# Second attention as one chain of eight heads, with other stages' work beside it

### Which function is being tuned?

```python
h = layernorm(x) * (1 + ca) + sa
x = x + ga * attention1(h)                       # 16 heads, DK 64, one K and V, not causal
h = layernorm(x) * (1 + cb) + sb                 # input of the second part, y below
q, k, v = split(rmsnorm(y, ln1) @ wqkv.T); q, k = rope(q), rope(k)
scores = q @ k.T * 8 ** -0.5                     # 16 heads of 8, 4 query heads share a key head
probs = softmax(where(causal, scores, lowest))
y = y + (probs @ v) @ wo
h = rmsnorm(y, ln2)
topw, topi = top_k(softmax(h @ gate.T), 2); topw = topw / sum(topw)
out = sum over 8 experts of (silu(h @ w1.T) * (h @ w3.T)) @ w2.T * weight_of_expert
x = x + gb * (y + out)
```

### What does the change do?

The eight heads (four of each batch) run as one chain of 96 steps. Head J has beside it the maxima of head J+1, also across the batches; the first 16 of head 0's 48 pieces are done ahead of the chain, its other 32 in steps 0 to 3 of head 0 and the 48 of head 1 in steps 4 to 11. The query stack, the transposes and the copies are done by halves of 512 tokens, through the bank XP in place of MX. P gets two more buffers, and the weighted sum of a step comes two steps later. Keys of the two batches have own buffers. The last projection, residual and norm of the first attention, four q/k/v projections, the turning of batch 1's keys, and the output projection, norm and router of batch 0 are put at given steps of the chain (BESIDE); those of batch 1 are put between the matmuls of batch 0's experts (LATER). The mean of squares and the Newton steps of the two late norms move to GpSimd.

```diff
+HEADS = B * HPG
+FSTEPS = 3 * HALF
+BESIDE = {(0, 0): [("out_b", 3, 0)], (0, 1): [("qkv", 4, 0)], (0, 2): [("qa", 1, 0)], (0, 3): [("qb", 0, 1)],
+          (0, 5): [("qa", 1, 1)], (0, 7): [("qb", 1, 0)], (0, 8): [("qkv", 5, 0)], (0, 9): [("qa", 2, 0)],
+          (0, 10): [("turn", 3, 0)], (1, 9): [("norm3", 3, 0)], (1, 10): [("qkv", 6, 0)], (1, 11): [("qkv", 7, 0)],
+          (2, 9): [("kt", 1, 0)], (2, 10): [("kt", 1, 1)],
+          (4, 5): [("aot", 0, 0)], (4, 7): [("wo2", 0, 0)], (4, 9): [("aot", 0, 1)], (4, 10): [("wo2", 0, 1)],
+          (5, 5): [("h4", 0, 0)], (5, 7): [("h4", 0, 1)], (5, 9): [("router", 0, 0)]}
+for J in range(HEADS):
+    BESIDE[J, 6] = [("out", J, 0)]
...
+LATER = {(0, 1): [("aot", 1, 0)], (0, 3): [("wo2", 1, 0)], (1, 1): [("aot", 1, 1)], (1, 3): [("wo2", 1, 1)],
+         (3, 1): [("h4", 1, 0)], (3, 3): [("h4", 1, 1)], (4, 1): [("router", 1, 0)]}
...
+def maxima_beside(J, step):
+    if J == 0:
+        return pieces(0, 16 + 8 * step, 24 + 8 * step) if step < 4 else pieces(1, 6 * step - 24, 6 * step - 18)
+    return pieces(J + 1, 4 * step, 4 * step + 4) if J + 1 < HEADS else []
...
+        KT = [[QHL[:, 2 * g:2 * g + 2, :].rearrange("p a q -> p (a q)") for g in range(NG)],
+              [x[:, :] for x in (KK[0], KK[1], KL[0], KL[1])]]
+        PX = [P[:, 0, :, :], P[:, 1, :, :], AT[:, 1, 0:NG, :], AT[:, 1, NG:2 * NG, :]]
...
+            def max_pieces(some):
+                for n, t, g, masked, k0, w in some:
...
+                    if n >= 2:
+                        pe.wait_ge(s["m2red"], n - 1)
+                    mm(MX[:, n % 2, 0:w], QTA[:, t * 128:(t + 1) * 128], KT[J // HPG][g][:, k0:k0 + w],
+                       start=True, stop=True).then_inc(s["m2"], 1)
...
+            for J in range(HEADS):
+                b = J // HPG
+                for step in range(FSTEPS):
...
+                    some = maxima_beside(J, step)
+                    for hh in range(2):
+                        n = J * ST2 + 2 * step + hh
+                        if n >= 2:
+                            pe.wait_ge(s["exp2"], n - 1)
...
+                        for g in (2 * hh, 2 * hh + 1):
+                            ins = mm(SC[:, n % 2, g % 2, off:CH], KT[b][g][:, kt * 128:(kt + 1) * 128],
+                                     QTB[J % 2][:, c * CH + off:(c + 1) * CH], start=True, stop=True)
+                        ins.then_inc(s["main2"], 1)
+                        half = len(some) // 2
+                        max_pieces(some[half * hh:half * hh + half])
+                    for event in BESIDE.get((J, step), []):
+                        taken(*in_xp)
+                        beside(*event)
+                        in_xp = event
+                    if step >= 2:
+                        weigh2(J, step - 2)
+                    elif J:
+                        weigh2(J - 1, PV2 + step - 2)
```

More of the change, by code:

```diff
@@ L46 @@
         FRONT[16 + 8 * part] = ("qkv", 2 * part)
+HEADS = B * HPG
[3 more added lines that the diff above has]
+          (0, 10): [("turn", 3, 0)], (1, 9): [("norm3", 3, 0)], (1, 10): [("qkv", 6, 0)], (1, 11): [("qkv", 7, 0)],
[3 rows of a table added]
+for J in range(HEADS):
+    BESIDE[J, 6] = [("out", J, 0)]
+    if J:
+        BESIDE[J, 0] = [("qb", J, 1)]
+        BESIDE[J, 3] = [("out", J - 1, 1)]
+        if J + 1 < HEADS:
+            BESIDE[J, 2] = [("qa", J + 1, 1)]
+            BESIDE[J, 4] = [("qb", J + 1, 0)]
+        if J + 2 < HEADS:
+            BESIDE[J, 8] = [("qa", J + 2, 0)]
+LATER = {(0, 1): [("aot", 1, 0)], (0, 3): [("wo2", 1, 0)], (1, 1): [("aot", 1, 1)], (1, 3): [("wo2", 1, 1)],
+         (3, 1): [("h4", 1, 0)], (3, 3): [("h4", 1, 1)], (4, 1): [("router", 1, 0)]}
+STACK = {(0, 0): (1, 0), (0, 4): (1, 1), (0, 8): (2, 0)}
+JOIN = {(0, 3): (0, 1), (0, 6): (1, 0), (0, 11): (1, 1)}
+for J in range(1, HEADS - 1):
+    STACK[J, 1] = (J + 1, 1)
+    if J + 2 < HEADS:
+        STACK[J, 6] = (J + 2, 0)
+    JOIN[J, 3] = (J + 1, 0)
+    JOIN[J, 11] = (J + 1, 1)
 class Chain:
@@ L63, in rows, with pieces @@
     return off, CH - off
-def item(t, g, piece):
-    return 4 * t + g if t < 4 else 16 + 8 * (t - 4) + 2 * g + piece
-def pieces(step):
+def pieces(J, start, end):
     every = []
@@ L76, in pieces @@
             every.append((t, g, 1, CH * (t // 4), (t % 4 + 1) * 128))
-    return every if step is None else every[5 * (step - 2):5 * (step - 1)] if step >= 2 else []
+    return [(J * ITEMS + i, *every[i]) for i in range(start, end)]
+def maxima_beside(J, step):
+    if J == 0:
+        return pieces(0, 16 + 8 * step, 24 + 8 * step) if step < 4 else pieces(1, 6 * step - 24, 6 * step - 18)
+    return pieces(J + 1, 4 * step, 4 * step + 4) if J + 1 < HEADS else []
 def build(nc, a_x, Wq, bq, Wk, bk, Wv, bv, Wo, bo, ln1, ln2, wqkv, wo, gate, w13, w2, cin, wmod, rope, out):
@@ L347, in beside @@
                     rope_sum(U // 4 - 4 + kt // 4)
+                if (U, kt) == (29, 6):
+                    pool.wait_ge(s["opb"], 3)
+                    pool.memset(late[:, 3, :], 0.0).then_inc(s["ksz"], 1)
             for U in range(UNITS):
@@ L359, in _ @@
                     beside(U, kt)
[L361 to L381, removed]
+            pool.wait_ge(s["main"], UNITS * STEPS)
@@ new lines, in _ @@
+            for x in KT[1]:
+                pool.memset(x.bitcast(F32), 0.0).then_inc(s["kz1"], 1)
+            for J in range(HEADS):
+                for c in range(NC):
+                    for kt in range(4 * c, 4 * c + 4):
+                        pvi = 4 * c + kt
+                        off, _ = rows(c, kt)
+                        for hh in range(2):
+                            pool.wait_ge(s["exp2"], J * ST2 + 2 * pvi + hh + 1)
+                            blk = PX[pvi % 4][:, 2 * hh:2 * hh + 2, off:off + 128]
+                            pool.affine_select(out=blk, in_=blk, compare_op=ALU.is_ge, fill=0.0, base=0,
+                                               pattern=[[0, 2], [1, 128]], channel_multiplier=-1).then_inc(s["tri2"], 1)
+                        if (J, pvi) == (0, 3):
+                            rope_sum(4)
+                        if (J, pvi) == (0, 10):
+                            rope_sum(5)
+                        if (J, pvi) == (0, 11):
+                            spread(6, HALF)
+                        if (J, pvi) == (1, 2):
+                            newton(9, HALF, True)
+                        if (J, pvi) == (1, 3):
+                            shift(3)
+                            spread_rms(4, HALF)
+                            newton(10, HALF, False)
+                        if (J, pvi) == (1, 11):
+                            rope_sum(6)
+                            rope_sum(7)
+                        if (J, pvi) == (4, 11):
+                            spread_rms(6, NT)
+                        if (J, pvi) == (5, 2):
+                            newton(11, NT, False)
@@ L504, in _ @@
                 exps(U, 3)
+                if U == UNITS - 1:
+                    act.wait_ge(s["kT"], 2)
+                    act.wait_ge(s["ktz"], 2)
+                    keys_turned(0, 0, MX[:, 0, :])
                 part = U // 8 - 1
@@ L531, in _ @@
                     norm3(part)
+            act.wait_ge(s["ktz"], 4)
+            keys_turned(0, 1, MX[:, 1, :])
             inverse(UNITS - 1)
[L534 to L605, removed]
-                    act.wait_ge(s["h4T"], 2 * b + c + 1)
-                    act.activation(HT[:, c * CH:(c + 1) * CH], MX[:, c, :], ACT.Copy, scale=lns[:, 1:2]).then_inc(s["h4Tc"], 1)
@@ new lines, in _, with beside @@
+            q_turned(0, 0, MX[:, 0, :])
+            out_a(3)
+            q_turned(0, 1, MX[:, 1, :])
+            q_with_max(0, 0, MX[:, 0, :])
+            def beside(kind, n, c):
+                if kind == "qa":
+                    q_turned(n, c, XP[:, :])
+                if kind == "qb":
+                    q_with_max(n, c, XP[:, :])
+                if kind == "norm3":
+                    turned3(n)
+                if kind == "kt":
+                    act.wait_ge(s["kz1"], 4)
+                    act.wait_ge(s["kT"], 2 * n + c + 1)
+                    keys_turned(n, c, XP[:, :])
+                if kind == "aot":
+                    act.wait_ge(s["aoT"], 2 * n + c + 1)
+                    act.activation(AOT[:, c * CH:(c + 1) * CH], XP[:, :], ACT.Copy).then_inc(s["aoTc"], 1)
+                if kind == "h4":
+                    act.wait_ge(s["h4T"], 2 * n + c + 1)
+                    act.activation(HT[n][:, c * CH:(c + 1) * CH], XP[:, :], ACT.Copy, scale=lns[:, 1:2]).then_inc(s["h4Tc"], 1)
@@ new lines, in squares4, with norm4 @@
+            def squares4(b, c):
+                act.wait_ge(s["h2b"], 2 * b + c + 1)
+                for t in range(HALF):
+                    ins = act.activation(XN[:, c, t, :], H2[b][:, c * HALF + t, :], ACT.Square,
+                                         accum_out=SS[:, c * HALF + t:c * HALF + t + 1])
+                ins.then_inc(s["ss"], 1)
```

(250 more changed lines are left out.)

361 lines of the change are left out of this document (128 added, 233 removed).

### What did one profiled run look like?

How to read it: one execution, slowest core, us unless ns; L and a number is a source line. 1 busy time by engine, 2 the same in 40 slices (tenths; PEclk the granted TensorE clock), 3 DMA queues, 4 the chain that set the end, 5 groups by cost and what they waited for, 6 DMA issues and landing times.

```text
span 1355.9 us, 17965 instructions
## 1 busy us (share of the span) xinstructions
PE 1232.0 (91%) x6616; PEld 650.8 (48%) x6616; DVE 770.3 (57%) x1542; ACT 605.8 (45%) x856; POOL 616.1 (45%) x442
## 2 busy tenths in 40 slices
PE   6899999999999999999995798987997698987997
PEld 3455544454444544444543444443565444443664
DVE  7676665666565765657622765560455756660455
ACT  2355654446544555444562344455322155456321
POOL 1588886779886898868892111111000011111000
PEclk8799999999999999999996899998899689999899
DMA  5000000000000000000000000000000000000000
GB/s 178 1 1 1 1 1 1 1 2 1 1 1 2 1 1 1 1 1 1 1 1 1 0 1 1 1 1 0 1 0 12 5 1 1 1 1 1 1 0 16
DMA packets 9335, 8.34 MB, mean 6 GB/s; under 512 B 3104, under 2 KB 8736, under 8 KB 8992
## 3 DMA queue, kind: packets, MB, share of 16 engines
q1 hardware_dynamic: 9248, 7.19, 1.7%
HBM read 6.01 MB, written 1.05 MB: 5 GB/s over the span
## 4 chain that ended last, share of the span: by engine, by line
PE 78%; DVE 9%; issue 4%; ACT 4%; POOL 3%; DMA 0%; SPq 0%; DVEq 0%; POOLq 0%; ACTq 0%
PE SC L1133 17%; PE PV L1144 16%; PE MX L1107 6%; PE PV L1267 5%; PE MX L1245 5%; PE SC L1311 4%; PE MX L1377 4%; PE SC L1366 4%; PE SC L1367 4%; DVE M L873 3%; POOL TS L358 3%; PE XP L1023 2%; PE XP L1090 2%; PE XP L1151 2%; PE MX L1231 2%
## 5 line engine op out<-in xcount | busy, mean ns | idle before, releaser
L358 POOL TENSOR_TENSOR TS<-TS,P 128x1024 f32<-128x1024 f32 x192 | 456.6, 2378 | 82.9 <-ACT P L455 61.5
L742 DVE TENSOR_REDUCE MC<-MX 128x2 f32<-128x1024 f32 x246 | 301.3, 1225 | 166.7 <-PE MX L1107 164.9
L455 ACT ACTIVATE P<-SC 128x1024 f32<-128x1024 f32 x256 | 248.8, 1023 | 200.9 <-PE SC L1133 199.7
L1144 PE MATMUL PV<-P,V 128*64 128x512 f32 x1024 | 246.2, 602 | 0.0
L377 POOL TENSOR_SCALAR_AFFINE_SELECT P<-P 128x256 f32<-128x256 f32 x128 | 51.8, 406 | 410.1 <-ACT P L574 409.3
L574 ACT ACTIVATE P<-SC 128x1024 f32<-128x1024 f32 (+1 forms) x192 | 148.8, 810 | 110.4 <-PE SC L1311 110.2
L1133 PE MATMUL SC<-QHL,KK 64*128 64x512 f32 x1024 | 165.3, 400 | 0.0
L870 DVE CUSTOM_DVE_ANT_0 TS<-MX,tri 128x128 f32<-128x128 f32 (+3 forms) x214 | 100.5, 484 | 81.5 <-PE MX L1245 78.3
L1245 PE MATMUL MX<-QHL,MWB 128*128 128x512 f32 (+3 forms) x320 | 117.6, 416 | 17.6 <-DVE M L873 9.5
L1144 PEld LDWEIGHTS PV<-P,V 128*64 128x64 f32 x1024 | 64.9, 136 | 118.6 <-issue 91.0
L1107 PE MATMUL MX<-KK,QHL 64*128 64x512 f32 x492 | 112.6, 453 | 4.4 <-DVE MC L742 3.5
(11 more groups left out here) (209 smaller groups left out, 1403.6 us busy)
## 6 DMA issues: line engine op xcount, KB each, us to landing
W13T<-in_L_ffn_w SPq DMA_DIRECT2D x1, 2048.0 KB, 8.1
X<-in_L_attn_x SPq DMA_DIRECT2D x2, 512.0 KB, 5.5
W2T<-in_L_ffn_w SPq DMA_DIRECT2D x1, 1024.0 KB, 9.9
MWB<-MR SPq DMA_DIRECT2D x64, 2.0 KB
out<-AT SPq DMA_DIRECT2D x4, 256.0 KB, 2.3
wqs<-in_L_attn_Wq SPq DMA_DIRECT2D x1, 512.0 KB, 4.2
wos<-in_L_attn_Wo SPq DMA_DIRECT2D x1, 512.0 KB, 5.3
AT<-in_L_wmod SPq DMA_DIRECT2D x1, 384.0 KB, 4.3
```

What stands on the lines that cost most here:

```text
L358: pool.tensor_tensor(TS[:, U % 2, :], TS[:, U % 2, :], buf1(kt), ALU.add).then_inc(s["sum"], 1)
L455: act.activation(buf1(kt), SCW[:, kt % 2, :], ACT.Exp, scale=DK ** -0.5).then_inc(s["exp"], 1)
L742: dve.tensor_reduce(MC[:, i % 2, :, i // 2], place(T, i), AX_X, ALU.max).then_inc(s["mred"], 1)
L1144: ins = mm(PV[64 * h:64 * h + 64, :], V1[b][:, kt, :], buf1(kt)[:, h * CH:(h + 1) * CH], start=(kt == 0), stop=(kt == NT - 1))
```

### How fast was the old version?

| what | before |
|---|---|
| median time of three runs | 1351.02 us |
| the profiled execution's own time | 1357.65 us |
| its span in the trace | 1355.9 us |
| TensorE busy | 1232.0 us (91%) |
| VectorE, ScalarE, GpSimd busy | 57%, 45%, 45% |
| experts of batch 0, of batch 1 | 962 to 1045 us, 1266 to 1349 us |
| reduction of a piece of 512 scores (L873, mean) | 689 ns |
| score, piece and weighting matmuls (L1311, L1245, L1267, means) | 400 to 520 ns |

### What was predicted before the run?

TensorE was taken to bound the steady part of the second attention, but not the gaps between heads. Gaps, front and head 0 gave minus 88, side work and experts plus 24, buffers and pieces minus 24: about 1263 us, range 1235 to 1292.

### What happened to the run time?

New time over old: 0.9689, so faster.

The changed kernel took 1310.23 us (median of four runs, 1306.86 to 1311.08) against 1351.74 us before in the same comparison: ratio 0.9689, 95% interval 0.9666 to 0.9711. It is 41.5 us faster, and 47 us slower than forecast. The profiled execution of after (1306.86 us) lies at the fast end of its runs and that of before (1357.65 us) above all of its own, so the two traces differ by 50.8 us, more than the medians.

The account below looks back on a forecast made before the run.

Parts of the forecast that it names:

- the stretch between the batches: From head 3 to head 4: 21 and 41 us of gaps go, head 3 grows by 18 us; minus 44 in all.
- Its gap of 21 us: After head 3, at a granted clock of 0.60: 21 us of short chains across engines, claimed to leave the path.
- its 25 us for head 3: Head 3 ran in about 25 us and would take about 43 with head 4's maxima beside it, plus 18.
- 4 us from each of six heads: In six heads, the third and fourth buffer of P and four pieces a step save perhaps 4 us each, minus 24.
- this lockstep of pieces and reductions: Heads 0 to 6: every second piece waits with nothing beside it, about 140 us more, 1403 us; chance of slower 0.03.
- The forecast's bound: Steady part of the second attention: TensorE bounds it, busy 38.5 of 43 us in a head with maxima, VectorE 27.
- Head 7 and its exit: After head 7: 25 us of short chains across engines at a granted clock of 0.73 leave the path, minus 25.
- Front and head 0: Ahead of the chain 51 us become about 12, minus 39; head 0 with 80 pieces grows from 48 to 68, plus 20.
- The experts: Experts of both batches: late work of batch 1 adds about 8 us, the output buffer about 6; plus 14.
- the late work of batch 1: Among the experts: batch 1's late work delays their products by about 8 us.
- The output buffer shared by the two batches: Between the two batches of the experts: the output buffer costs about 6 us.
- Side work beside scores: In the heads: projections, transposes and router moved beside scores cost TensorE about 10 us.

### Why the kernel became faster, and by half of what was forecast

**The main cause of the gain.** Serial stretches no longer stand alone. Before, a batch ended with a projection, norm and router, and the next began with turned keys and 48 pieces of maxima, all as short chains across engines at a granted clock of 0.56 to 0.76. From the first scores of head 3 to those of head 4 (without the experts) 87.9 us became 42.3. Put back one at a time in the changed kernel, the maxima of head 4 ahead of head 4 cost 24 us and the output projection, norm and router of batch 0 behind head 7 cost 13 us: 37 of the 41.5 us gained (by the ratios 32 of 42).

The forecast had this step right in mechanism. For the stretch between the batches it was right in size too, minus 44 forecast (62 us of gaps, less 18 for a head that takes maxima in) and minus 45.6 measured, but in part by luck. Its gap of 21 us ended with 6 us of the experts' products, which began at 956.1 us, and its 25 us for head 3 were short by about 4: the last weighted sum of head 3 ended at 939.1 us, 28.6 us after its first scores.

**The step that failed: 4 us from each of six heads by two more buffers of P and four pieces a step, minus 24 us.** Heads 1, 2, 4, 5 and 6 together went from 219.2 to 222.3 us. Side work makes 10.6 us of this, the amount by which they are longer than five times head 3. A head without side work went from 42.7 us before (heads 5 and 6) to 42.3 (head 3), both at a granted clock of 1.00: 0.4 us and not 4. Before the change, exponentials (which also free the scores' banks) held TensorE for 3.3 us in two heads, so even all of it was 1.7 us a head. With two buffers of P and weights one step late again, the kernel took 1307.3 us, the same within the interval.

What the runs show in its place are two hand-offs at single resources:

- The maxima's pieces go through two halves of MX, and TensorE waits for VectorE's reduction. With reductions of 128 columns in place of up to 512 the kernel took 1251.7 us, 58 less. The forecast named this lockstep of pieces and reductions as the way to a slower kernel, and put it at nothing in its sum.
- The weighted sums go through one bank PV, and ScalarE's copy out of it stands behind two exponentials. With the copy ahead of them the kernel took 1284.9 us, 25 less. This wait came with the change: before it the copy stood ahead of the next exponentials, and in the heads with maxima TensorE waited for no copy, where it now waits 2.1 us a head.

With both edits the kernel took 1227.5 us, 83 less, and head 3 took 33.6 us, all of it TensorE. So the waits for exponentials did go, but the copy's came, and the named waits for reductions grew from 1.5 to 2.5 us a head.

**The forecast's bound, "TensorE is busy 38.5 of 43 us", was read wrong.** It left 4.5 us of slack, and the slack in head 3 of the changed kernel was 8.7. A busy TensorE in this profile holds waits within: with the same matmuls its busy time in head 3 is 37.1 us with the full reductions and the late copy, and 33.6 without either wait.

**Head 7 and its exit: minus 25 forecast, minus 11.9 measured.** The forecast took the 25 us from 1241 to 1266 us off whole. But head 7's last weighted sum began at 1243.5 us and the experts' first products at 1259.9, so only about 16 us stood between them; the rest was work of head 7 and of the experts. After the change, head 7 with its exit took 30.9 us: the copies hold it for 3.9 us (with the copy ahead it took 26.4), and the last two weighted sums, the last copy and the last turning follow the scores, 3.1 us, with nothing beside them.

**Front and head 0: minus 19 forecast, minus 4 measured.** The first scores came at 742.9 us and not at about 735. The 19 us ahead of them ran at a granted clock of 0.58, and half of the output projection took 5.95 us there where the other half took 3.48 beside head 0. By the Trainium skill's page "TensorE: Matmul & The Clock Gate", section "What's actually happening", the clock has two levels, 1.2 and 2.4 GHz, and the lower one is the default from which activity releases it. 0.58 is mostly the lower level; TensorE stands busy for 14.6 of these 19 us, in short chains across engines.

Head 0 took 74.7 us, not 68: 80 pieces with their reductions, at a granted clock of 0.84 on average. With short reductions it took 56.8, at a clock of 1.00. In the kernel with head 4's maxima put back, whose head 0 is the same as here, it took 69.8 at 0.96. So of the 18 us about 13 are the hand-off at MX and about 5 the clock, an estimate from these three executions.

**The experts: plus 14 forecast, plus 7.7 measured.** From the first product to the next batch it took 90.6 us against 88.1, 2.5 more. But the first eight products, which ran at the lower clock before (6.2 us at 0.59), took 3.6 us at 1.00. So the late work of batch 1 cost about 5 us (estimate: 2.5 and 2.6), not 8. The output buffer shared by the two batches cost what was forecast: TensorE's longest wait there is 5.8 us, until the transfer out of 2.30 us has landed and the sum is cleared. This wait was not tried on its own.

**Side work beside scores** was sized about right at 10 us, by the 10.6 us above. Seven events of batch 0 cost at least 4.3 us beside scores and 21.7 us behind the chain.

What stays open: how much of the 58 us belongs to a wait for a free half of MX, which a third half would cure, and how much to VectorE's total time. Both fall with a shorter reduction, and a third half was not tried. Nor were the four pieces a step tried alone.

### What carries over to other kernels?

What hiding a serial stretch beside a pipelined one pays is its length alone less what the host grows by: here 21.7 us less about 4 for the tail of a batch, and 38.7 us less 15.4 for 48 pieces of maxima. What more buffers bring is bounded by what their absence costs: ask who releases the bound engine, and count only those waits. A copy that frees a single accumulator belongs ahead of the same engine's longer work, as soon as its input is complete. Here moving one copy by one place was worth 25 us, more than half of what the whole change had brought, and the change itself had moved it behind the exponentials. So when a chain is laid out anew, compare who waits for whom before and after, not only how long a stretch is.

### What did the runs show of the hardware?

A reduction out of PSUM on VectorE took 291 ns for 128 columns and 691 ns for 512: 400 ns for 384 columns, 1.04 ns each. The Trainium skill's page "VectorE: DVE Perf Modes" gives VectorE's clock as 0.96 GHz (section "Specifications") and says that a PSUM operand in fp32 keeps it at one element a cycle (section "Why PSUM operands drop a tier"). The two rows agree. By them a shorter reduction here means fewer columns.

The waits that the profile puts down to a releaser were a lower bound. In heads 1 to 6, at a granted clock of 0.99 in both executions, the waits named for reductions fell by 15.9 us with the short reductions (16.6 to 0.7) and those for the copy rose by 4.2, but the six heads became 34.1 us shorter (264.6 to 230.5). VectorE had also held weight loads back (9.1 us of their idle time in head 3 are put down to reductions), and matmuls that count as busy were stretched: TensorE's busy time in these heads fell from 231.8 to 212.4 us with the same matmuls. For the copy the two numbers were close, 16.3 us of named waits and 20.6 us between the traces.
